# Attention gate multiplied into the projection's weights, and the order of the modulation work at three boundaries

**Profile.** One profiled execution on the slowest core, in us unless ns is written; L12 is line 12 of the kernel. 1 busy time (PEld: TensorE's weight loads), 2 busy tenths in 40 slices (PEclk: granted clock), 3 DMA queues, 4 the chain that ended last, 5 costly groups with the idle time before them and its releaser, 6 DMA issues.

```text
span 486.0 us, 6147 instructions; the slowest of 8 cores (481.1 to 486.0 us)
## 1 busy us (share of the span) xinstructions
PE 448.1 (92%) x2261; PEld 296.9 (61%) x2261; DVE 278.7 (57%) x355; ACT 199.5 (41%) x326; POOL 123.4 (25%) x124
## 2 busy tenths in 40 slices
PE   1779999999998999999989898899999799999996
PEld 0557664333475888888758764343337478888874
DVE  1467845757565954534446787876646166614225
ACT  1371135567427523322373344554672464102000
POOL 5421005113222500200138699345231100000000
PEclk9979999999998999999999998898999689999999
DMA  7949921536407283142052054276340614300002
GB/s 199 293 148 246 207 70 58 131 87 168 140 15 246 25 305 130 29 162 86 1 194 88 1 131 111 47 192 153 67 151 25 217 43 146 114 1 0 1 0 86
DMA packets 30759, 54.87 MB, mean 113 GB/s; under 512 B 3637, under 2 KB 4917, under 8 KB 30730
## 3 DMA queue, kind: packets, MB, share of 16 engines
q1 hardware_dynamic: 29722, 54.40, 39.5%
q10 hardware_dynamic: 1008, 0.08, 0.1%
HBM read 40.71 MB, written 1.05 MB: 86 GB/s over the span
## 4 chain that ended last, share of the span: by engine, by line
PE 67%; issue 12%; DVE 8%; POOL 3%; DMA 3%; ACT 2%; POOLq 2%; SPq 1%; DVEq 1%; ACTq 0%
PE psum L609 10%; PE psum L610 9%; PE psum L611 9%; PE psum L752 6%; PE psum L742 5%; PE psum L760 5%; PE psum L724 4%; DVE row_max L1075 3%; DMA raw<-in_qk 3%; PE psum L622 3%; PE psum L624 3%; PE psum L623 3%; POOL sinv L1140 2%; PE psum L775 2%; PE psum L776 2%
## 5 line engine op out<-in xcount | busy, mean ns | idle before, releaser
L1075 DVE TENSOR_REDUCE row_max<-psum 128x2 f32<-128x1024 f32 x64 | 75.0, 1216 | 19.5 <-PE psum L724 19.5
L930 ACT ACTIVATE probs<-psum 128x512 f32<-128x512 f32 x128 | 66.1, 605 | 40.1 <-PE psum L742 40.1
L609 PE MATMUL psum<-h_high,w_high 128*128 128x512 f32 (+1 forms) x184 | 74.5, 405 | 5.4 <-DVE h_low L1051 5.3
L610 PE MATMUL psum<-h_low,w_high 128*128 128x512 f32 (+1 forms) x184 | 73.0, 397 | 0.0
L611 PE MATMUL psum<-h_high,w_low 128*128 128x512 f32 (+1 forms) x184 | 72.8, 396 | 0.0
L609 PEld LDWEIGHTS psum<-h_high,w_high 128*128 128x128 f32 (+1 forms) x184 | 35.1, 191 | 16.0 <-issue 7.5
L622 PE MATMUL psum<-stacks,qk 128*128 128x512 f32 (+1 forms) x108 | 42.3, 392 | 0.2 <-DVE stacks L472 0.2
L624 PE MATMUL psum<-stacks,qk 128*128 128x512 f32 (+1 forms) x108 | 42.1, 390 | 0.0
L623 PE MATMUL psum<-stacks,qk 128*128 128x512 f32 (+1 forms) x108 | 42.1, 390 | 0.0
L742 PE MATMUL psum<-stacks 98*128 98x512 f32 x128 | 40.1, 433 | 0.3
L611 PEld LDWEIGHTS psum<-h_high,w_low 128*128 128x128 f32 (+1 forms) x184 | 35.0, 190 | 8.0
(11 more groups left out here) (131 smaller groups left out, 718.3 us busy)
## 6 DMA issues: line engine op xcount, KB each, us to landing
raw<-in_mod SPq DMA_DIRECT2D x12, 1024.0 KB, 5.3
stacks<-qk SPq DMA_DIRECT2D x96, 128.0 KB, 2.5
raw<-in_a SPq DMA_DIRECT2D x6, 1024.0 KB, 8.0
raw<-in_down SPq DMA_DIRECT2D x6, 1024.0 KB, 6.3
raw<-in_qk SPq DMA_DIRECT2D x4, 1024.0 KB, 11.5
raw<-in_v SPq DMA_DIRECT2D x2, 1024.0 KB, 7.6
raw<-in_proj SPq DMA_DIRECT2D x2, 1024.0 KB, 7.8
raw<-in_g SPq DMA_DIRECT2D x2, 1024.0 KB, 5.3
```

The costliest lines, as they stand in the source:

```text
L609: pe.matmul(target, sh, mh, start=(i == 0), stop=False)
L610: pe.matmul(target, sh, ml, start=False, stop=False)
L930: act.activation(probs[:, kt % 2, h, :], bank[b], ACT.Exp, scale=SCALE).then_inc(*exped.post((l, g, kt, h)))
L1075: dve.tensor_reduce(row_max[:, g % 2, heads, qt], psum[:, b:b + 2, :], AX.X, ALU.max).then_inc(*max_read.post((l, g, qt, pair)))
```

**Old kernel.**

| | before |
|---|---|
| time, median of 3 runs | 488.34 us (487.7 to 520.24) |
| the profiled execution | 487.83 us, slowest core's span 486.0 us |
| spans of the 8 cores | 481.1 to 486.0 us |
| TensorE busy | 448.1 us (92%) |
| VectorE busy | 278.7 us (57%) |
| ScalarE busy | 199.5 us (41%) |
| GpSimd busy | 123.4 us (25%) |
| chain that ended last | PE 67%, issue 12%, DVE 8%, POOL 3%, DMA 3% |

**Computes.**

```
mod = (silu(c) or c) @ w_ada + b_ada            # 6 rows: shift, scale, gate; shift, scale, gate
h   = norm(x) * (1 + scale_msa) + shift_msa     # layer 0: layer norm; layer 1: rms norm
o   = attention(h) @ w_proj + b_proj            # 16 heads of 32
x   = x + gate_msa * o
h2  = norm(x) * (1 + scale_mlp) + shift_mlp
x   = x + gate_mlp * mlp(h2)                    # layer 0: GELU, 2048 wide; layer 1: SwiGLU, 1365 wide
```

**Modification.** The attention gate's 512 values are multiplied into the columns of the projection's weights (step `fold`, one GpSimd instruction over 128x2048 values, in place in the raw buffer, ahead of the weights' split). The update of x after a projection is then one VectorE addition for each tile, where it was a multiplication and an addition. The updates after the MLPs are as before. In layer 1 the split of the projection's weights comes later: its high part on ScalarE goes from the first group of the attention loop to the second, its low part on GpSimd too, where it stands ahead of the `bias` step. At boundaries 0 and 2 the broadcast matmul of the next gate and its `gate` addition come after the second (layer 0) or the first (layer 1) chunk of the MLP's first products, the ScalarE copy of its row after `modulate`, and the order of the other steps there is new. At boundary 1 the `gate` addition stands ahead of `whole` and `modulate`, where it stood behind them.

```diff
@@ -133,18 +133,24 @@
             ("update", stage), ("stats", n), ("apply", n), ("turn", n)))
         rows = [("mod_rows", l, j, b + i) for i, j in enumerate((shift, scale, gate_of))]
         copies = [("mod_copy", *r[1:]) for r in rows]
-        outs = [("mod_out", l, shift, b + 3), ("mod_out", l, scale, b), ("mod_out", l, gate_of, b + 1)]
+        outs = [("mod_out", l, shift, b + 3), ("mod_out", l, scale, b)]
+        gate_steps = [("mod_out", l, gate_of, b + 3), ("gate", l, gate_of)]
         if stage == 1:
 
             s = [product[0], update[0], product[1], stats[0], update[1], product[2], apply[0], stats[1], update[2], turn[0],
                  product[3], apply[1], stats[2], turn[1], rows[0], rows[1], update[3], stats[3], apply[2], copies[0], turn[2],
-                 outs[0], copies[1], rows[2], outs[1], copies[2], ("occupy", 2, b + 2), apply[3], turn[3], outs[2],
+                 outs[0], copies[1], rows[2], outs[1], copies[2], ("occupy", 2, b + 2), apply[3], turn[3], *gate_steps,
                  ("occupy", 3, b)]
+            return s + entry(n), []
         else:
-            s = [*product, update[0], stats[0], update[1], stats[1], update[2], apply[0], copies[0], turn[0], rows[0], rows[1],
-                 stats[2], update[3], apply[1], turn[1], outs[0], copies[1], apply[2], stats[3], turn[2], outs[1], rows[2],
-                 copies[2], apply[3], turn[3], outs[2], ("occupy", 3, b + 2)]
-        return s + [("whole", n)] + [("modulate", n, c) for c in range(DC)] + [("gate", l, gate_of)]
+            s = [*product, update[0], stats[0], update[1], stats[1], apply[0], update[2], apply[1], stats[2], turn[0],
+                 rows[0], copies[0], update[3], turn[1], rows[1], stats[3], apply[2], copies[1], outs[0], turn[2],
+                 outs[1], apply[3], ("occupy", 2, b + 2), turn[3], rows[2], ("occupy", 4, b)]
+        return s + entry(n) + [copies[2]], gate_steps
+
+    def entry(n):
+
+        return [("whole", n)] + [("modulate", n, c) for c in range(DC)]
 
     def products(l, ring):
 
@@ -158,7 +164,7 @@
     s += [("mod_rows", 0, SHIFT_MSA, 4), ("mod_copy", 0, SHIFT_MSA, 4)] + [("apply", 0, t) for t in range(TT)]
     s += [("turn", 0, 0), ("mod_out", 0, SHIFT_MSA, 6), ("turn", 0, 1), ("mod_rows", 0, SCALE_MSA, 5), ("mod_copy", 0, SCALE_MSA, 5), ("turn", 0, 2),
           ("split", ("qk", 0, 0), "dve", "dve", "pool"), ("mod_out", 0, SCALE_MSA, 7), ("turn", 0, 3), ("occupy", 13, 4)]
-    s += [("whole", 0)] + [("modulate", 0, c) for c in range(DC)]
+    s += entry(0)
     for l in range(2):
 
         ring = iter([4, 5, 6, 7] * 8)
@@ -175,7 +181,7 @@
             pairs = {(g, kt): [("max", l, g + 2, kt, 1)] for g in range(2) for kt in range(TT)}
             extras = {(1, 2): [("rows", l, 2, 0)], (2, 1): [("rows", l, 3, 0), ("split", ("proj", 0, 0), "dve", "dve")],
                       (2, 2): [("split", ("a", 0, 0), "dve", "dve")], (3, 0): [("split", ("a", 0, 1), "dve", "dve")],
-                      (0, 3): [("stack", l, 2)], (1, 3): [("stack", l, 3)]}
+                      (0, 3): [("stack", l, 2), ("fold", ("proj", 0, 0))], (1, 3): [("stack", l, 3)]}
         else:
             s += [("ones",), ("gate_in", 3)] + [("high", ("v", 1, 0), c) for c in range(DC)]
             ring = iter([4, 5, 6, 7] * 8)
@@ -184,7 +190,7 @@
             def Q(half, t):
                 return [("Q", half, t, next(ring)), ("square", half, t)]
 
-            s += Q(0, 0) + Q(0, 1) + [("rms", 0, 0), ("split", ("v", 1, 0), "parts", "dve")] + Q(0, 2)
+            s += Q(0, 0) + Q(0, 1) + gate_steps + [("rms", 0, 0), ("split", ("v", 1, 0), "parts", "dve")] + Q(0, 2)
             s += [("rms", 0, 1), ("rope", 0, 0), ("rms", 0, 2)] + Q(0, 3) + [("rope", 0, 1), ("rms", 0, 3)] + Q(1, 0) + [("rope", 0, 2)]
             s += [Q(1, t)[0] for t in range(1, TT)] + [("rope", 0, 3), ("rms", 1, 0), ("square", 1, 1)]
             s += [("occupy", 14, 4), q(0), k(0), ("stack", l, 0), ("rms", 1, 1), ("square", 1, 2), v(0), maximum(0, 0), v(1), ("rms", 1, 2),
@@ -202,9 +208,9 @@
                      (0, 3): [maximum(2, 1)], (1, 0): [pair(2, 2, 1)], (1, 1): [pair(2, 3, 1)], (1, 2): [pair(3, 0, 0)],
                      (1, 3): [maximum(3, 1)], (2, 0): [pair(3, 2, 1)], (2, 1): [pair(3, 3, 1)], (2, 2): [("rows", l, 3, 0)]}
             proj_high = [("high", ("proj", 1, 0), c) for c in range(DC)]
-            extras = {(1, 3): [("bias", 2)], (0, 0): proj_high[0:1], (0, 1): proj_high[1:2], (0, 2): [("stack", l, 2)],
-                      (0, 3): proj_high[2:4] + [("split", ("proj", 1, 0), "parts", "pool")],
-                      (1, 2): [("load", NAT_PIECE)], (2, 0): [("stack", l, 3)],
+            extras = {(0, 2): [("stack", l, 2)], (0, 3): [("fold", ("proj", 1, 0))], (1, 1): proj_high[0:1],
+                      (1, 2): [("load", NAT_PIECE)] + proj_high[1:2],
+                      (1, 3): proj_high[2:4] + [("split", ("proj", 1, 0), "parts", "pool"), ("bias", 2)], (2, 0): [("stack", l, 3)],
                       (2, 3): [("split", ("a", 1, 0), "dve", "dve")], (3, 0): [("split", ("g", 1, 0), "dve", "dve")]}
 
         for g in range(NG):
@@ -227,8 +233,9 @@
         s += [("values", l, NG - 1, TT - 1), ("sums", l, NG - 1, TT - 1), ("o_copy", l, NG - 1)]
         s += [("inverse", l, NG - 1), ("scale", l, NG - 1), ("o_split", l, NG - 1)]
 
-        s += tail(2 * l, [("proj", l, 0, 0, DC - 1), ("proj", l, 1, 0, DC - 1), ("proj", l, 0, DC - 1, DC),
+        t, gate_steps = tail(2 * l, [("proj", l, 0, 0, DC - 1), ("proj", l, 1, 0, DC - 1), ("proj", l, 0, DC - 1, DC),
                           ("proj", l, 1, DC - 1, DC), ("proj", l, 2, 0, DC), ("proj", l, 3, 0, DC)])
+        s += t
 
         if l == 0:
             s += [("bias", 1), ("bias_in", 2), ("gate_in", 2)]
@@ -239,6 +246,8 @@
                       7: [("down", 1, 2), ("g", 1, 2)], 10: [("rest", 1, 0)]}
         for j in range(CHUNKS[l]):
             s += [(up, l, j) for up in ("a", "g")[:l + 1]]
+            if j == 1 - l:
+                s += gate_steps
             if (l, j) == (0, 8):
                 s += [("angles",)]
             if LAG <= j < LAST[l] + LAG:
@@ -248,7 +257,8 @@
             s += [("down", l, j)]
         last = [("last", l, t) for t in range(TT)]
         if l == 0:
-            s += tail(1, last)
+            t, gate_steps = tail(1, last)
+            s += t
         else:
             for t in range(TT):
                 s += [last[t], ("update", 3, t)]
@@ -395,7 +405,7 @@
         o_ready = {"dve": signal("o_ready_dve"), "pool": signal("o_ready_pool")}
         o_scaled = {"dve": signal("o_scaled_dve"), "pool": signal("o_scaled_pool")}
         acc_read, hid_ready, gated = signal("acc_read"), signal("hid_ready"), signal("gated")
-        x_done = signal("x_done")
+        x_done, folded = signal("x_done"), signal("folded")
         sum_ready, reduced, trig_ready = signal("sum_ready"), signal("reduced"), signal("trig_ready")
         roped = {"dve": signal("roped_dve"), "pool": signal("roped_pool")}
 
@@ -450,7 +460,7 @@
 
         def split_high(engine, copy, p, *function):
 
-            engine.wait_ge(*raw_in[raw_slot(p)].at(p))
+            engine.wait_ge(*(folded.at(p) if p[0] == "proj" else raw_in[raw_slot(p)].at(p)))
             if slot_before(p):
                 engine.wait_ge(*used(slot_before(p)))
             if p in DOWNS and p[2] == 0:
@@ -768,7 +778,7 @@
                             wait_split(pe, p)
                         pe.wait_ge(*o_ready[o_engine(c1 - 1)].at((l, c1 - 1)))
                     if c0 == 0:
-                        banks.claim(pe, acc_bank(0, t), acc_read, (2 * l, t))
+                        banks.claim(pe, acc_bank(0, t), x_done, (2 * l, t))
                     _, wh, wl = views(p)
                     for c in range(c0, c1):
                         oh, ol = h_high[:, c, t * P:(t + 1) * P], h_low[:, c, t * P:(t + 1) * P]
@@ -858,7 +868,7 @@
 
                     p, c = step[1:]
                     if c == 0:
-                        act.wait_ge(*raw_in[raw_slot(p)].at(p))
+                        act.wait_ge(*(folded.at(p) if p[0] == "proj" else raw_in[raw_slot(p)].at(p)))
                         act.wait_ge(*used(slot_before(p)))
                     src, high, _ = views(p)
                     ins = act.activation(high[:, c, :], src[:, c, :], ACT.Copy)
@@ -1127,6 +1137,10 @@
                         dve.wait_ge(*last_done.at((s // 2, t)))
                     if s < 3 and t == 0:
                         dve.wait_ge(*biased.at(s))
+                    if s % 2 == 0:
+                        dve.tensor_tensor(x[:, t, :], bank[acc_bank(s, t)], x[:, t, :], ALU.add
+                                          ).then_inc(*x_done.post((s, t)))
+                        continue
                     dve.tensor_tensor(fulls[t], bank[acc_bank(s, t)], gate[:, s % 2, :], ALU.mult
                                       ).then_inc(*acc_read.post((s, t)))
                     dve.drain()
@@ -1199,6 +1213,13 @@
```

(7 more changed lines are left out.)

**Predicted.** TensorE was taken as busy for 92% of the span, with the change acting at the three boundaries where it waits; -3.1 - 4.1 + 2.0 + 1.5 + 0.5 = -3.2 us gave 485.1 us, range 481.8 to 488.6 us.

**Effect.** Run time went up by 2.6%.

The changed kernel takes 501.77 us (median of 5 runs, 498.89 to 547.78), and its time is 1.0259 of the kernel before, with an interval of 1.0229 to 1.0288: slower by 2.6%, where 485.1 us had been predicted. Some executions of every kernel here, the one before too, are slowed on one die, which ratios leave out; the first four experiments ran on a chip where cores 0 to 3 were slowed throughout, so their times are read beside the kernel before on that chip, and their traces on cores 4 to 7.

A forecast was written before the change was run, and what follows sets the result against it.

The forecast's parts named there:

- The step that failed: Layer 1's attention: the fold takes 4.7 us on GpSimd in the split's low part's place; plus 0.5 us for ScalarE waiting.
- The strongest way to a slower kernel: Layer 1's attention: GpSimd's low split part and bias additions delay a scaling, ScalarE waits, TensorE stops some 5 us, 490 us.
- Boundary 0, -3.1 us: Between layer 0's projection and MLP: one addition a tile and the new order start the turn earlier, minus 3.1 us.
- Boundary 2, -4.1 us: Between layer 1's projection and MLP: without the gate's row ahead, the turn starts near 382.5, not 386.61, minus 4.1 us.
- The gates' broadcasts, +2.0 us: Both MLPs' products: the gate's broadcast, 1.02 us on TensorE, moves there twice from idle time, plus 2.0 us.
- Boundary 1, +1.5 us: Between layer 0's MLP and layer 1: the gate's addition, waiting for its broadcast, now precedes `whole`, plus 1.5 us.

The follow-up runs named there:

- the first four experiments: Changed kernel with load behind stack transfers, 506.25 us; fold after rotary step, 510.08; both edits, 501.05; layer 1's fold undone, 500.88; kernel before, 502.73.

**Why the prediction was wrong.**

Main cause, as measured: multiplying the gate into layer 1's projection weights opened two holes in that layer's attention loop, which took 60.5 us before and 73.1 us after on an ordinary core, 79.6 us on the worst. In the first, a VectorE instruction with both operands in SBUF took 4.7 instead of 0.4 us beside the multiplication on GpSimd; in the second, a load that waits until the multiplied weights are split stood in SyncE's queue ahead of twelve needed transfers and held them back by 8.3 us. With both holes closed and the rest of the change kept, the kernel took 0.9976 of the time before (0.9953 to 0.9999), where the change as made took 1.0259.

- **The step that failed** is the one that priced the fold in layer 1. The prediction had it take 4.7 us on GpSimd, in the old place of the split's low part, and allowed 0.5 us for ScalarE waiting behind GpSimd. Its 4.7 us are right; the place isn't the old one and the wait isn't ScalarE's. The old low part ran from 317.4 to 322.0 us, when VectorE was taking maxima from PSUM. The fold has no ScalarE step to wait for, starts as soon as GpSimd is free, at 311.3 us, and meets a VectorE rotary step with both operands in SBUF, of which two instructions then take 6.0 instead of 1.7 us. The interval between two sets of scores there is 9.5 us instead of 4.2. With the fold held back until that step ended, it was 4.0 to 4.7 us. In layer 0 the same multiplication met only maxima from PSUM and cost nothing that the trace shows, as predicted.
- **The second hole was not in the sum at all.** The prediction followed the low part's delay only along GpSimd and ScalarE. It also frees the raw buffer for a load of modulation weights, which nobody needs for another 40 us, but which stands in SyncE's queue ahead of the twelve transfers that feed the last attention group. Those were issued 10.1 us behind the load before them, instead of 1.8. The two intervals around them grew from 3.0 and 3.0 us to 5.5 to 12.0 and 4.5 to 5.5 us; with that load moved behind the transfers, all else equal, they were 3.0 and 3.0 again.
- **The strongest way to a slower kernel** was named as a stop of some 5 us through a late scaling on GpSimd and ScalarE's order. The place was near, the mechanism wrong: that scaling did come late (4.9 to 6.6 us behind the start of a set of scores, the tenth of the 16, where before it came 2.1 us behind it), and in the kernel with the load moved it is as late and costs TensorE nothing.
- **Boundary 0, -3.1 us** predicted: 12.0 to 9.2 us, -2.8. Right. It named the single VectorE operation and the order together; with the order alone and neither projection multiplied the boundary took 9.8 to 9.9 us, so the order gave 2.2 us and the operation 0.6.
- **Boundary 2, -4.1 us** predicted: 12.8 to 9.3 us, -3.5. The mechanism, the last apply and turn no longer behind the gate's row, is right. The 4.1 us were read from the slowest core, where the gate's row took 1.93 us at a granted clock of 0.5, against 1.07 us at full clock on core 1; on that core the boundary fell from 15.0 to 9.3 us. With two operations a tile it took 9.2 to 9.3 us in one kernel and 9.6 us in another: the multiplication gave 0.3 us at most.
- **The gates' broadcasts, +2.0 us** predicted: the two MLP stages grew by 1.5 and 1.4 us, together 2.9. The term was sized by the broadcast alone. On core 1 it holds the products behind it back by 0.9 us in each MLP (in layer 0 `L620` starts at 156.22; without the broadcast it would start 0.23 us, the usual step, behind 155.13). In layer 0 a later product then stands for the `gate` addition and starts 0.4 us late; in layer 1 the second product now waits 0.32 us for `h_low`. The remaining 0.1 to 0.2 us of each was not taken apart.

```profile
155.13 1.02 PE L662 MATMUL psum<-row,pick 128*128 128x512 f32 x2
156.22 0.39 PE L620 MATMUL psum<-h_low,w_high 128*128 128x512 f32 x1
...
159.18 0.50 PE L619 MATMUL psum<-h_high,w_high 128*128 128x512 f32 x1 [0.27 <-DVE gate L1038]
```

- **Boundary 1, +1.5 us** predicted: 10.8 to 12.4 us, +1.6. Right. Not foreseen was what follows: layer 1's first products take 49.9 instead of 48.8 us, and their granted clock is 0.93 instead of 0.97. TensorE stood 2.84 us ahead of the first of them, before 1.19 us, and the products behind it span up to 0.63 us each, where they had spanned 0.39 to 0.50 us.

So on an ordinary core the stages outside the loop come to about -1.2 us, against -3.7 predicted, and the kernel with both holes closed shows nearly that (0.9976, or -1.2 us of 488).

**What to carry to other kernels.**

Before work is moved to GpSimd, list what VectorE does in the same microseconds, instruction by instruction, and whether both operands lie in SBUF; a free engine is not a free place, and taking away the wait that used to hold a GpSimd instruction back can move it onto such a stretch. When a step that frees a buffer moves later, follow it into the queue that issues transfers: an unhurried load that waits for that buffer holds everything behind it. And price a "fold" against what it saves where it acts: here the order of steps gave 5.4 to 5.7 of the 6.3 us gained at boundaries 0 and 2, and could have been had without it. And look at the granted clock of the row that a price is read from: a row of 1.93 us on the slowest core was 1.07 us on the others.

**What the runs showed of the hardware that was not expected.**

A VectorE instruction held by GpSimd looks busy in the profile, not idle. The row of the two rotary instructions shows 6.02 us of work, and no wait is listed; only its length gives it away. By source line, core 1 of the kernel after and then of the kernel before (shortest, median and longest duration in ns):

```profile
L517 DVE TENSOR_TENSOR full<-probs,swap x8: 420/427/444, 263.5 to 275.7; 128x256 f32<-128x256 f32 x8
L517 DVE TENSOR_TENSOR full<-raw,swap x2: 1357/3047/4737, 310.3 to 311.6; 128x256 f32<-128x256 f32 x2
```

```profile
L507 DVE TENSOR_TENSOR full<-raw,swap x2: 414/888/1361, 309.3 to 310.6; 128x256 f32<-128x256 f32 x2
```

The second of the two is the one that the fold holds: 4.74 us instead of 0.41. It begins 0.24 us behind the fold and ends 0.29 us behind it. The first takes 1.36 us in both kernels, though the fold begins while it runs, and in both it ends 0.29 us behind GpSimd's own addition of the rotary step, which had begun before it. So one GpSimd instruction held it each time, the kernel before paid about 0.9 us for that too, and 1.69 us is not what the pair takes undisturbed: the eight others of this shape take 0.42 to 0.44 us each.

Six of these eight ran beside a GpSimd instruction of some 3 us on 128x16 values in SBUF, and none was held (core 1 after):

```profile
263.14 3.12 POOL L1154 TENSOR_TENSOR sinv<-sinv,minus_half 128x16 f32<-128x16 f32 x1
263.54 0.76 DVE L517 TENSOR_TENSOR full<-probs,swap 128x256 f32<-128x256 f32 x2
```

So the length of a GpSimd instruction alone does not say what it holds. Those that held VectorE here worked on 128x512 values (1.55 us) and on 128x2048 (4.70 us); what makes the difference was not tried.

A hole can cost more than its length, since TensorE comes back at a lower clock. The windows of core 5 after, behind the first hole and around the second (columns: stretch, its length, busy time of each engine with its instructions, granted clock, DMA share, GB/s):

```profile
317.30:327.00 9.70, 9.38 (x37) 4.55 (x38) 5.41 (x8) 3.15 (x6) 0.00 (x0) 0.55 0.42 96
357.60:363.10 5.50, 1.05 (x12) 0.13 (x4) 2.18 (x1) 1.12 (x3) 2.11 (x1) 1.00 0.97 224
363.10:367.70 4.60, 4.57 (x21) 1.44 (x21) 0.00 (x0) 2.66 (x5) 0.00 (x0) 0.63 0.28 105
367.70:373.60 5.90, 5.90 (x44) 2.16 (x40) 5.44 (x5) 4.13 (x8) 2.19 (x1) 1.00 0.00 1
```

After 5.5 us nearly without work the granted clock is 0.63 over the next 4.6 us, a mix of the levels of 1.2 and 2.4 GHz, and that interval takes 4.6 us for what takes 3.0 us at full clock; eight products of `values` span 1.94 us in it, and 1.07 us after it. Of the 12.6 us lost on core 1, the two holes' own intervals are 5.3 and 2.5 us, the ones behind them 1.7 us (7.46 instead of 5.74, at a granted clock of 0.56 instead of 1.00) and 1.6 us. Another 1.4 us is the eighth interval, 6.4 us at a granted clock of 0.77; it is as long on the slowest core of the kernel before, so not all of the 12.6 us belongs to the holes. The interval behind the first hole does not always grow: on core 0 it is 5.8 us, as before, at a granted clock of 0.76.
